# Extra matmuls on TensorE in the attention, and the first head's operands loaded first

## The edit

In the ramp, a matmul over the whole array (128 rows, 512 columns of plain f32) follows each of the 14 steps of `ahead` and writes to the first of the shifted banks. In each quad one matmul of 128 rows and 512 columns in f32r goes ahead of the second raw unit, into the slot that this unit then overwrites. Nobody reads either result. SyncE waits for the first head's two loads to land, issues the second head's, and only then the load of the values.

```diff
-def softmax_attention_stage(nc, a, scratch, w1, w2, ec):
+def softmax_attention_stage(nc, a, scratch, w1, w2, ec, x3_own):
...
             load_stack(0)
+            sp.wait_ge(stack_ld[0], STACK_LD)
+            load_stack(1)
             sp.dma_start(v_in, scratch["v"]).then_inc(v_ld, 16)
-            for h in range(1, SETS):
+            for h in range(2, SETS):
                 load_stack(h)
...
+            def keep_warm():
+                pe.matmul(S2[0][:, :], x3_own[:, 0, 0:P], x3_own[:, 0:2, :].rearrange("p t d -> p (t d)"), start=True, stop=True)
+
+            def fill(k):
+                h, u = divmod(LEAD + 2 * k + 1, UNITS)
+                if h < H:
+                    into = free_slot(raw_slot(h, u))
+                    now = (k + 1) // QUADS
+                    pe.matmul(into[:, 0:512], ks[:, now % SETS, 0:P], qs[:, now % SETS, :], start=True, stop=True)
+
             for i in range(LEAD):
                 ahead(i)
+                keep_warm()
             shifted(0)
             shifted(1)
             for k in range(H * QUADS):
...
                 shifted(at + 4)
+                fill(k)
                 ahead(LEAD + 2 * k + 1)
                 shifted(at + 5)
```

More of the change, by code:

```diff
@@ L1698, in post_ln_block @@
             ec = ExpertConstants(nc, small)
-            softmax_attention_stage(nc, a, scratch, w1, w2, ec)
+            softmax_attention_stage(nc, a, scratch, w1, w2, ec, x3_own)
             experts_stage(nc, scratch, ec, x3_own, w1, w2, out)
```

## What the kernel has to compute

```python
scores = jnp.einsum('bhsk,bhtk->bhst', Q[..., :KPH], K) / math.sqrt(KPH)
attn = jax.nn.softmax(scores, axis=-1)
ao = jnp.einsum('bhst,bhtv->bhsv', attn, V)
...
mla_out = ao @ o_w + o_b
```

## Where the time went without the edit

| | before |
|---|---|
| median of 3 runs (lowest to highest) | 1009.63 us (1008.81 to 1010.93) |
| the profiled execution's own time | 1006.48 us |
| its span, slowest core (all cores) | 1004.7 us (998.2 to 1004.7) |
| mean granted clock of the cores | 0.808 to 0.813 |
| busy, share of the span: TensorE | 88% |
| VectorE / ScalarE / GpSimd | 50% / 35% / 14% |

### Profiler output for the unedited kernel

One profiled execution on the slowest core, in us unless ns is written; L12 is line 12 of the kernel. 1 busy time (PEld: TensorE's weight loads), 2 busy tenths in 40 slices (PEclk: granted clock), 3 DMA queues, 4 the chain that ended last, 5 costly groups with the idle time before them and its releaser, 6 DMA issues. The chain is left out here.

```text
span 1004.7 us, 13699 instructions; the slowest of 8 cores (998.2 to 1004.7 us)
## 1 busy us (share of the span) xinstructions
PE 884.5 (88%) x5440; PEld 609.3 (61%) x5440; DVE 503.1 (50%) x939; ACT 352.8 (35%) x604; POOL 137.1 (14%) x179
## 2 busy tenths in 40 slices
PE   2999999999999999999871278999998989989997
PEld 1788888888888888898760022232232223248796
DVE  5645555545555464544443445545555555036556
ACT  1812355124442253422210044444445444522221
POOL 2450110002000010000102111311321222000000
PEclk9999999999999999999975555555555555559999
DMA  7410010000100001000005412032032020000000
GB/s 218 113 55 1 1 43 1 1 1 22 64 1 1 2 32 32 2 1 1 14 31 155 91 59 71 22 77 69 25 74 69 28 65 2 1 1 1 1 1 22
DMA packets 31168, 36.92 MB, mean 37 GB/s; under 512 B 12536, under 2 KB 19968, under 8 KB 30848
## 3 DMA queue, kind: packets, MB, share of 16 engines
q1 hardware_dynamic: 27568, 29.15, 10.4%
q0 software_dynamic: 1872, 6.82, 2.2%
q10 hardware_dynamic: 1664, 0.07, 0.1%
HBM read 28.96 MB, written 6.82 MB: 36 GB/s over the span
## 5 line engine op out<-in xcount | busy, mean ns | idle before, releaser
L1252 DVE TENSOR_REDUCE tops<-raw 128x1 f32<-128x1024 f32 x128 | 154.1, 1222 | 149.9 <-PE raw L1327 148.4
L1306 ACT ACTIVATE pt<-shifted 128x512 f32<-128x512 f32 x256 | 135.4, 599 | 184.2 <-PE shifted L1371 184.2
L1371 PE MATMUL shifted<-qs,ks 26*128 26x512 f32 x256 | 126.6, 779 | 45.0 <-DMA qs<-top_rows 31.7
L1371 PEld LDWEIGHTS shifted<-qs,ks 26*128 26x128 f32 x256 | 48.6, 285 | 181.0 <-issue 82.9
L1327 PE MATMUL raw<-ks,qs 24*128 24x512 f32 x256 | 100.1, 758 | 25.0 <-DMA ks<-k_parts 17.9
L1385 PE MATMUL av<-pt,v_all 128*9 128x512 f32 x512 | 120.5, 1034 | 0.0
L847 PE MATMUL num_den<-vt,work 128*128 128x65 f32 x512 | 71.2, 262 | 0.0
L847 PEld LDWEIGHTS num_den<-vt,work 128*128 128x128 f32 x512 | 67.3, 192 | 0.0
L1327 PEld LDWEIGHTS raw<-ks,qs 24*128 24x128 f32 x256 | 38.4, 291 | 37.8 <-DVE tops L1252 18.8
L737 PE MATMUL upd<-wo,work 128*128 128x256 f32 x256 | 58.0, 379 | 0.8 <-ACT work L661 0.8
L844 PE MATMUL num_den<-state,qT 128*128 128x130 f32 x256 | 55.4, 298 | 1.1 <-ACT work L680 1.1
(11 more groups left out here) (193 smaller groups left out, 1389.3 us busy)
## 6 DMA issues: line engine op xcount, KB each, us to landing
w_in<-in_L_ffn_w SPq DMA_DIRECT2D x16, 512.0 KB, 9.3
qs<-q_parts SPq DMA_DIRECT2D x16, 256.0 KB
ks<-k_parts SPq DMA_DIRECT2D x16, 256.0 KB
k_parts<-parts SPq DMA_DIRECT2D x12, 256.0 KB, 3.0
x<-in_x POOLq DMA_DIRECT2D x4, 512.0 KB, 4.5
x<-in_L_attn_Wf POOLq DMA_DIRECT2D x4, 512.0 KB, 4.4
qs<-top_rows SPq DMA_DIRECT2D x128, 2.0 KB
x_norm<-in_x POOLq DMA_DIRECT2D x3, 512.0 KB, 5.2
```

What stands on the lines that cost most here:

```text
L1252: v.tensor_reduce(tops[:, h % 2, half, tile:tile + 1], S1[n % 2][:, :], axis=AX.X, op=ALU.max).then_inc(slot_taken, 1)
L1306: s.activation(pt[:, r % PT, :], S2[r % SHIFT_BANKS][:, :], ACT.Exp, scale=KPH ** -0.5).then_inc(exp_done, 1)
L1371: pe.matmul(S2[r % SHIFT_BANKS][:, :], ks[rows, h % SETS, i * P:(i + 1) * P], qs[rows, h % SETS, :], start=True, stop=True).then_inc(shift ...
```

## Forecast, written ahead of the run

The prediction took TensorE at the lower clock level to bound the attention. It counted 60% of an at most 57 us gain, 34 us: 1009.6 - 34 is about 975 us, with a range of 940 to 1027 us.

## On the chip

Change in run time: +4.2%.

| | before | after |
|---|---|---|
| median of 4 runs (lowest to highest) | 1009.22 us (1006.99 to 1010.93) | 1050.84 us (1048.49 to 1054.12) |
| ratio after / before, 95% interval | | 1.0416 (1.0381 to 1.0451) |
| span, slowest core (all cores) | 1004.7 us (998.2 to 1004.7) | 1048.8 us (1039.7 to 1048.8) |
| mean granted clock of the cores | 0.808 to 0.813 | 0.798 to 0.809 |

The account below looks back on a forecast made before the run.

Parts of the forecast that it names:

- What bounds the attention: Softmax attention, about 300 us: TensorE, busy 276.60 us at granted clock 0.50, sets the pace at 18.75 us per head.
- That closing the gaps would raise the clock: Attention quads: with gaps closed the clock rises, a quad falls from 4.7 to 2.9 us; 34 us gained is counted.
- A filler's cost: One added 512-column matmul per quad costs about 0.4 us; 64 quads cost at most 26 us, likelier 12.
- That a filler partly hides in TensorE's waits: In each quad, the added matmul partly fills the 0.48 us gap in which TensorE awaits ScalarE.
- The head's own chain as the limit of the gain: Turn of maxima to first shifted matmul stays 8.65 us; a head takes at least 15.2 us, gain at most 57 us.
- The ramp and the load order: Ahead of the quads: extra matmuls and reordered loads hide in a 20.98 us wait or cost up to 2 us.
- The rival that the prediction named: Attention: activity isn't enough, clock stays at 0.50, each filler is paid for, about 1022 us; chance of slower 0.30.

## Review

### Why the prediction was wrong

The forecast was 975 us, with 1027 us as the upper bound; measured were 1050.84 us, a ratio of 1.0416 (1.0381 to 1.0451). Two steps failed: the clock, which was to rise and give back 34 us, did not rise, and the change cost 42 us where about 12 were allowed.

The main cause of the loss: the matmul added to a quad, the filler, uses all 128 rows of the array and stands between a shifted matmul and a raw pair that ran side by side on different row groups. So it takes its own 0.72 us and their overlap too. Where a turn of the maxima or a sum of the partial outputs follows, which are themselves on the whole array, that makes 1.42 us. It happens 27 times. On core 5 the quads with a turn lost 17.4 us, those with a sum 14.3 us and the others 7.4 us, 39 us together. With no filler in the quads the kernel took 1012.73 us, so the ramp and the load order add 3 us.

- **What bounds the attention** (TensorE at the lower clock level) was read rightly. Lengthening its work moved the end almost one for one.
- **That closing the gaps would raise the clock** was the likeliest case of the prediction and set its direction, and it failed. TensorE's busy share went from 92% to 98%, its waits for ScalarE from 13.3 to 2.8 us on one core, and the granted clock of the attention stayed at 0.51. The same fillers read as plain f32, 2.0 us each from start to start at the lower level, did raise it, to 0.71 on that core, with a busy share of 88%. The Trainium skill (TensorE: Matmul & The Clock Gate, "What's actually happening") says that activity releases the throttle. The plain-f32 run agrees, but the busy share of the records did not order these kernels by their clock.
- **A filler's cost** put the time outside the range. The prediction divided the 1.21 us of a shifted matmul, a raw pair and a shifted matmul by three and took 0.4 us, at most 26 us in 64 quads and likelier 12. But those overlap, so a share of their time is not the price of a matmul that lets nothing overlap. Measured were 0.72 us from its start to the next and 1.42 us in effect ahead of a turn. Fillers confined to one row group, with the same columns, cost 0.40 us there, and the kernel took 1022.89 us: the 0.4 us would have been right for that kernel. With only 64 columns on the whole array it took 1040.55 us.
- **That a filler partly hides in TensorE's waits** was right, but only in the quads with neither a turn nor a sum. With the 29 fillers alone that stand there, the ratio was 1.0022 (0.9998 to 1.0046), against 1.0030 (1.0009 to 1.0052) without any. They took the place of the waits for ScalarE, 0.48 and 0.25 us, and of part of the 0.55 us that TensorE waits for each head's maxima, a wait that this step did not count.
- **The head's own chain as the limit of the gain** was right in kind, and shown where the clock rose. With the plain-f32 fillers it was 8.57 us from the turn of a head's maxima to its first shifted matmul, against the 8.65 us read before. TensorE waited 2.57 us of it and was at the lower level behind it. A quad at the higher level took 3.12 us there, with its larger filler, against the 2.9 us assumed. Even then the profiled run took 1074.75 us, as the larger fillers cost more than the clock gave.
- **The ramp and the load order** were taken at up to 2 us and cost 3 us (ratio 1.0030 without the quads' fillers). The ramp's matmuls do hide, as was said: on core 5 the wait for the first maxima fell from 23.6 to 11.4 us while its end moved by only 4.5 us. What does not hide is the load order, which the prediction put into that same wait. The wait ends when SyncE, issuing its loads back to back, comes to the send of the maxima, and the new order holds SyncE up for 6.8 us at its start; the send went from 568.45 to 573.04 us. This is read from the traces; no run has the one without the other.
- **The rival that the prediction named** (no clock, each filler paid for, 1022 us) was the right mechanism with the cost too small: 12 us where 39 were paid in the quads and 3 ahead of them.

The Trainium skill (TensorEngine Tiling (Array Packing), "Key Properties") states that changing the tiling mode drains TensorE. The trace agrees: the shifted matmul, the filler and the raw pair start 0.72 us apart where shifted and raw matmuls of different row groups start within 0.01 us. Placed next to the weighing, which also spans all rows, the filler left the shifted-raw overlap alone, and the kernel took 1036.92 us, 14 us less than the whole change; about 13 us of that are the place's, and the rest may be the clock's, which was 0.50 to 0.58 by core.

### What to carry to other kernels

Price an added matmul by what stands beside it in the queue: one on the whole array between matmuls on separate row groups costs its own slot plus the overlap that it breaks, and it costs most where another whole-array matmul follows. Here a busy share of 98% in overlapping records went with the lower clock level, so read the granted clock of the stretch itself. Before counting on a wait to hide something, find what ends it: a wait for a DMA can end with the issuing engine's turn in its own sequence. And a clock that rises is given back where the faster work then runs into a transfer.

### What the runs showed of the hardware

- In the changed ramp, plain-f32 matmuls on the whole array (2.08 us of every 2.73 us) ran at the lower level for 25 us on core 5 (542.12 to 567.05 us) before the level rose. Behind the 11.45 us wait that followed it was the lower one again. In the quads of core 5, plain-f32 fillers brought the rise once per head.
- With fillers in the even quads the level differed from core to core on the same program. Busy time by engine over the attention, core 2 and then core 4; the last three columns are clock, DMA share and GB/s:

```profile
600.00:890.00 290.00, 261.82 (x1127) 87.96 (x1126) 138.40 (x145) 138.55 (x257) 61.68 (x87) 0.59 0.17 45
...
600.00:890.00 290.00, 277.48 (x1121) 91.50 (x1117) 137.32 (x138) 137.89 (x257) 61.72 (x87) 0.52 0.19 45
```

  Core 2 had a span of 997.6 us and core 4 one of 1009.4. A core that gets the clock does not help while another sets the end. What makes the difference was not settled.
- Sixty-four columns in place of 512 shortened the time from the filler's start to the next from 0.72 to 0.35 us: 448 columns took 0.37 us. By an estimate in proportion 64 take 0.05 us, and 0.30 us of the slot does not depend on the columns. Between matmuls of one row group that part is not there: with the filler on the raw matmul's own group the turn stood 1.15 us behind the filler's start in place of 0.72, so 512 columns took 0.43 us.
